# Local layers of four sequences in one pipeline, low-rank and delta layers in one stage, weights fetched once

**Trace summary.** How to read it: one execution, slowest core, us unless ns; L and a number is a source line. 1 busy time by engine, 2 the same in 40 slices (tenths; PEclk the granted TensorE clock), 3 DMA queues, 4 the chain that set the end, 5 groups by cost and what they waited for, 6 DMA issues and landing times. The chain is left out here.

```text
span 4118.9 us, 37254 instructions
## 1 busy us (share of the span) xinstructions
PE 3491.0 (85%) x12292; PEld 1521.2 (37%) x12324; DVE 2634.2 (64%) x3344; ACT 2036.1 (49%) x3557; POOL 1674.7 (41%) x840
## 2 busy tenths in 40 slices
PE   7988996776898899677778999999999997689599
PEld 3433443443343344344423333333333332233233
DVE  4444663443444466344339999999999999545444
ACT  4513552332452355233258777777777776422322
POOL 0002442221000144312129898898888898100000
PEclk9999997887999999878789999999999999989899
DMA  2002000000100200000000000000000000200200
GB/s 63 1 0 72 1 1 10 10 10 10 55 1 0 72 1 1 10 10 10 10 16 0 1 1 0 1 1 0 0 1 1 0 1 6 81 0 0 81 0 5
DMA packets 72084, 55.60 MB, mean 13 GB/s; under 512 B 31220, under 2 KB 61252, under 8 KB 71132
## 3 DMA queue, kind: packets, MB, share of 16 engines
q1 hardware_dynamic: 71900, 53.31, 4.7%
HBM read 42.81 MB, written 3.15 MB: 11 GB/s over the span
## 5 line engine op out<-in xcount | busy, mean ns | idle before, releaser
L1430 POOL TENSOR_TENSOR m_bx<-m_bb,m_dx 128x1024 f32<-128x1024 f32 x384 | 901.3, 2361 | 139.6 <-DVE m_h L1881 121.7
L1881 DVE TENSOR_TENSOR_SCAN m_h<-ps,m_bx 128x512 f32<-128x512 f32 x768 | 895.5, 1207 | 12.4 <-ACT ps L1747 9.7
L1576 PE MATMUL ps<-m_h,ident 128*128 128x512 f32 x1536 | 722.6, 592 | 2.9 <-DVE m_h L1887 2.9
L536 POOL TENSOR_TENSOR s_p<-s_p,s_ri 128x1024 f32<-128x1024 f32 x128 | 242.2, 1893 | 943.4 <-DVE s_ri L711 943.4
L1747 ACT ACTIVATE ps<-m_dl,mw_a 128x512 f32<-128x512 f32 x768 | 520.1, 690 | 178.2 <-DVE m_h L1881 176.2
L1887 DVE TENSOR_TENSOR m_h<-m_h,ps 128x1024 f32<-128x1024 f32 x384 | 468.5, 1220 | 11.6
L1576 PEld LDWEIGHTS ps<-m_h,ident 128*128 128x128 f32 x1536 | 292.7, 191 | 256.3 <-issue 236.1
L1532 PE MATMUL ps<-m_parts,sel 96*128 96x512 bf16 x768 | 288.3, 385 | 104.9 <-DVE m_h L1887 94.1
L456 ACT ACTIVATE fsg<-ps,fba 128x512 f32<-128x512 f32 x128 | 87.9, 687 | 293.6 <-PE ps L427 293.6
L1737 ACT ACTIVATE m_bb<-ps 128x512 f32<-128x512 f32 x384 | 225.7, 588 | 1.8 <-PE ps L1532 1.2
L471 DVE SCALAR_TENSOR_TENSOR fsg<-ps,fbb,fsg 128x512 f32<-128x512 f32 x128 | 96.1, 751 | 192.2 <-ACT fsg L456 192.2
(11 more groups left out here) (370 smaller groups left out, 6103.6 us busy)
## 6 DMA issues: line engine op xcount, KB each, us to landing
c_v<-c_v SPq DMA_DIRECT2D x8, 512.0 KB, 4.7
fwa<-in_L_wa SPq DMA_DIRECT2D x16, 256.0 KB
fwb<-in_L_wb SPq DMA_DIRECT2D x16, 256.0 KB
fwc<-in_L_ffn_w SPq DMA_DIRECT2D x16, 256.0 KB
c_v<-c_v SPq DMA_DIRECT2D x8, 384.0 KB, 5.8
ewa<-in_L_ffn_W SPq DMA_DIRECT2D x16, 128.0 KB, 2.6
ewb<-in_L_ffn_W SPq DMA_DIRECT2D x16, 128.0 KB, 2.7
ewc<-in_L_ffn_W SPq DMA_DIRECT2D x16, 128.0 KB, 2.7
```

Source lines behind the costliest of these rows:

```text
L536: pool.tensor_tensor(pr[:, n % RING, :, :], pr[:, n % RING, :, :], ri[:, n % RING, :, None].to_broadcast([P, 2, S]), ALU.mult).then_inc(s[ ...
L1430: pool.tensor_tensor(m.bx[:, u % DEEP, :, :], m.bb[:, u % DEEP, None, :].to_broadcast([P, ET, S]), m.dx[:, u // NS % 2, :, :], ALU.mult).t ...
L1576: mm = pe.matmul(ps[:, BANK_Y + e, :], k.ident[:, :], m.hh[:, u % RING, e, :], start=False, stop=(u % NS == NS - 1))
L1881: dve.tensor_tensor_scan(m.hh[:, u % RING, e, :], ps[:, BANK_DA + e, :], m.bx[:, u % DEEP, e, :], 0.0, ALU.mult, ALU.add).then_inc(s["h_sb ...
```

**Old kernel.**

| | before |
|---|---|
| median time, us (3 runs) | 4125.56 (4123.36 to 4132.89) |
| the profiled execution, us | 4120.47 |
| its span, us | 4118.9 |
| mean granted clock of TensorE | 0.934 |
| busy, us | PE 3491.0, DVE 2634.2, ACT 2036.1, POOL 1674.7 |
| moved by DMA | 55.60 MB |
| local weights, one fetch (sizes of the DMA list added up) | about 5.0 MB |

**Task.**

```python
x = x + _L0_attn_ref(_layernorm(x), ...)      # attention with a Taylor feature map
x = x + _L0_ffn_ref(_layernorm(x), ...)       # mixture of 8 experts, 2 chosen
x = x + _L1_attn_ref(_layernorm(x), ...)      # softmax attention, 16 heads
x = x + _L1_ffn_ref(_layernorm(x), ...)       # two layers of local attention (window 64) and gated FFN
x = x + _L2_attn_ref(_layernorm(x), ...)      # six mamba blocks
x = x + _L2_ffn_ref(_layernorm(x), ...)       # x @ W.T + b + x @ (up_aux @ (lora_up @ (lora_down @ down_aux))).T
x = x + _L3_attn_ref(_layernorm(x), ...)      # delta scan, below
x = x + _L3_ffn_ref(_layernorm(x), ...)       # mixture of 8 experts, 2 chosen

def _layer(x, wqkv, qs, ksc, wo, lg, lb, w1, b1, w2, b2):     # one local layer, DEPTH = 2
    q, k, v = jnp.split(shift_token(x) @ wqkv, 3, axis=-1)
    q, k = rotary_xpos(l2norm(q) * qs, l2norm(k) * ksc)       # 8 heads of 64
    x = x + local_attention(q, k, v) @ wo
    h = layernorm(shift_token(x)) * lg + lb
    a, g = jnp.split(h @ w1 + b1, 2, axis=-1)
    return x + (a * jax.nn.gelu(g)) @ w2 + b2

def step(h, inp):                                             # delta scan, 16 heads of 8
    q_t, k_t, vsum_t, beta_t = inp
    h = h * beta_t[..., None, None] + (k_t * vsum_t[..., None])[:, :, None, :]
    return h, jnp.einsum('bhj,bhjk->bhk', q_t, h)
# output: layernorm(x + o @ Wo + b_o) * ln_g + ln_b
```

**Patch.**

- The first loop now ends with the softmax stage, which writes its result to x_mid. The local stage stands behind the loop, reads all four sequences from x_mid, and runs one pipeline of eight items: layer 0 of sequences 0 to 3, then layer 1.
- The local weights are fetched once, in a block ahead of the first loop.
- The low-rank and delta stages become one stage for all four sequences, which takes the result of the mamba stage where it lies in SBUF (y_mid is gone), and writes x_mid for each sequence as it is ready.
- The weights of mixture "f" are fetched once, from this new stage; each pass of the last loop reads its two sequences from x_mid, runs mixture "f" and stores.
- In the new stage the four normalisations run sequence by sequence over banks 4 to 7 of PSUM, the bias is added by GpSimd, and the last normalisation has its table of functions loaded once.

The diff, cut to its core (of the new stage the part of ScalarE is left out):

```diff
-def stage_moe(nc, k, name, mo, FT):
+def stage_moe(nc, k, name, mo, FT, g, x_from=None):
...
+            if x_from is not None:
+                @block.sync
+                def _(sp):
+                    sp.dma_start(k.x[:, :, :], x_from[bass.ds(g * GROUP, GROUP), :, :].rearrange("b p s -> p b s")).then_inc(s["x_in"], 16)
+                    sp.wait_ge(s["x_in"], 16)
             @block.tensor
             def _(pe):
+                if x_from is not None:
+                    pe.wait_ge(s["x_in"], 16)
                 ln_tensor(pe, k, s, k.x)
...
-def stage_softmax(nc, k, w, later):
+def stage_softmax(nc, k, w, g_iter, x_mid):
...
-                load_ahead(sp, later)
+                sp.wait_ge(s["x_new"], GROUP)
+                sp.dma_start(x_mid[bass.ds(g_iter * GROUP, GROUP), :, :].rearrange("b p s -> p b s"), k.x[:, :, :]).then_inc(s["x_out"], 16)
+                sp.wait_ge(s["x_out"], 16)
...
+def stage_fetch(nc, later):
+    with nc.Block() as block:
+        @block.sync
+        def _(sp):
+            load_ahead(sp, later)
...
-def stage_local(nc, k, w, wls, g, x_mid):
+def stage_local(nc, k, w, wls, x_mid):
...
-    ITEMS = 2 * GROUP
+    ITEMS = 2 * BATCH
...
         sb = lambda n, sh: mem.enter_context(nc.sbuf_tensor(n, sh, F32))
-        hs = sb("c_hs", [P, GROUP, S])
+        hs = sb("c_hs", [P, BATCH, S])
+        y2 = sb("c_y", [P, GROUP, S])
...
-        ps, y = k.ps, k.y
-        tab = lambda i: tab0 if i < GROUP else k.rot
+        ps = k.ps
+        x = lambda c: (k.x, k.xn)[c // GROUP][:, c % GROUP, :]
+        y = lambda c: (k.y, y2)[c // GROUP][:, c % GROUP, :]
+        tab = lambda i: tab0 if i < BATCH else k.rot
...
             @block.sync
             def _(sp):
+                for c in range(BATCH):
+                    sp.dma_start(x(c), x_mid[c, :, :]).then_inc(s["x_in%d" % c], 16)
                 for i in range(ITEMS):
...
                         pe.wait_ge(s["exp_sb"], 2 * at)
+                    else:
+                        pe.wait_ge(s["xn_ready"], BATCH)
                     for j in range(2):
                         pe.matmul(ps[:, BANK_S + j, :], k.identb[:, :], flat(k.band[:, :, :]), start=True, stop=False, skip_group_check=True)
...
+                for c in range(BATCH):
+                    pe.wait_ge(s["x_in%d" % c], 16)
+                    pe.matmul(ps[:, c, :], k.mean_mat[:, :], x(c), start=True, stop=True).then_inc(s["ln_mean"], 1)
+                for c in range(BATCH):
+                    pe.wait_ge(s["ln_sq"], c + 1)
+                    pe.matmul(ps[:, c, :], k.mean_mat[:, :], k.sq[:, c % GROUP, :], start=True, stop=True).then_inc(s["ln_var"], 1)
                 for layer in range(2):
                     pe.wait_ge(wls[layer].loaded, wls[layer].dmas)
                 pe.wait_ge(s["edge"], 2)
...
+                    dve.tensor_tensor(y(c), x(c), ps[:, c, :], ALU.subtract).then_inc(s["ln_xc"], 1)
                 dve.wait_ge(s["edge"], 2)
                 for layer in range(2):
                     dve.wait_ge(wls[layer].loaded, wls[layer].dmas)
-                for c in range(GROUP):
+                for c in range(BATCH):
+                    dve.wait_ge(s["ln_rstd"], c + 1)
+                    dve.tensor_tensor(y(c), y(c), ps[:, c, :], ALU.mult).then_inc(s["xn_ready"], 1)
                     dve.wait_ge(s["xn_ready"], c + 1)
                     shift(c, "hs_in")
...
                 for c in range(BATCH):
                     sp.dma_start(m.y(c), x_mid[c, :, :]).then_inc(s["x_in%d" % c], 16)
                 for c in range(BATCH):
-                    sp.wait_ge(s["y_new"], CHAINS - BATCH + c + 1)
-                    sp.dma_start(y_mid[c, :, :], m.y(c)).then_inc(s["y_out"], 16)
-                sp.wait_ge(s["y_out"], 16 * BATCH)
+                    sp.wait_ge(s["x_in%d" % c], 16)
             @block.gpsimd
...
-def stage_lowrank(nc, k, w, mw, later, g, x_mid, y_mid):
...
-def stage_delta(nc, k, w):
...
+def stage_mid(nc, k, w, mw, later, x_mid):
+    H, D = 16, 8
+    with ExitStack() as mem, Stage(nc, "x_in wts xb_sb mean0 cen0 sq0 var0 log0 rstd0 y_sb xa_sb mean1 cen1 sq1 var1 log1 rstd1 n1_sb "
+                                   "m1_ps m1_sb m2_ps m2_sb lo_ps lo_sb low_ps xb2_sb mean2 cen2 sq2 var2 log2 rstd2 n2_sb "
+                                   "block0 block_rdy fold_ps fold_sb proj_ps beta_sb vs_sb qs_sb kv_sb g_sb o_sb out_ps r_sb "
+                                   "mean3 cen3 sq3 var3 log3 rstd3 r_norm r_aff x_new x_out") as s:
         sb = lambda n, sh: mem.enter_context(nc.sbuf_tensor(n, sh, F32))
         wt, b = sb("r_w", [P, P]), sb("r_b", [P, 1])
         ld, lu = sb("r_ld", [100, 4]), sb("r_lu", [4, 50])
         da, ua = sb("r_da", [100, P]), sb("r_ua", [50, P])
         m1, m2, lo = sb("r_m1", [4, P]), sb("r_m2", [50, P]), sb("r_lo", [P, P])
         wk, wo, wqt, wvt = [sb(n, [P, P]) for n in ("d_wk", "d_wo", "d_wqt", "d_wvt")]
         wb, cols = sb("d_wb", [P, H]), sb("d_cols", [P, 4])
         blk = sb("d_blk", [P, H, D])
         wqs, wvs = sb("d_wqs", [P, P]), sb("d_wvs", [P, P])
         wbr = sb("d_wbr", [P, H, D])
+        cen, sq, xn = [sb(n, [P, BATCH, S]) for n in ("d_cen", "d_sq", "d_xn")]
+        beta, vs, qs, kv, g, o = [sb(n, [P, 2, S]) for n in ("d_beta", "d_vs", "d_qs", "d_kv", "d_g", "d_o")]
+        r = cen
         ps = k.ps
+        y = lambda c: (k.x, k.y)[c // GROUP][:, c % GROUP, :]
+        x = lambda c: (k.xn, k.xc)[c // GROUP][:, c % GROUP, :]
+        LNB = 4
+        PROJ = 0
         with nc.Block() as block:
             @block.sync
             def _(sp):
+                for c in range(0, BATCH, GROUP):
+                    sp.dma_start((k.xn, k.xc)[c // GROUP][:, :, :], x_mid[c:c + GROUP, :, :].rearrange("b p s -> p b s")).then_inc(s["x_in"], 16)
+                for dst, src in ((wt, w["L2_ffn_W"]), (b, w["L2_ffn_b"]), (ld, w["L2_ffn_lora_down"]), (lu, w["L2_ffn_lora_up"]),
+                                 (da, w["L2_ffn_down_aux"]), (ua, w["L2_ffn_up_aux"]), (wk, w["L3_attn_Wk"]), (wo, w["L3_attn_Wo"]),
+                                 (wqt, w["L3_attn_Wq"]), (wvt, w["L3_attn_Wv"]), (wb, w["L3_attn_Wbeta"]), (cols, w["L3_cols"])):
                     sp.dma_start(dst[:, :], src).then_inc(s["wts"], 16)
+                load_ahead(sp, later)
+                for c in range(BATCH):
+                    sp.wait_ge(s["x_new"], c + 1)
+                    sp.dma_start(x_mid[c, :, :], x(c)).then_inc(s["x_out"], 16)
+                sp.wait_ge(s["x_out"], 16 * BATCH)
             @block.gpsimd
             def _(pool):
                 pool.memset(blk[:, :, :], 1.0).then_inc(s["block0"], 1)
                 pool.wait_ge(s["block0"], 1)
                 pool.affine_select(out=blk[:, :, :], in_=blk[:, :, :], compare_op=ALU.is_ge, fill=0.0, base=0,
...
                 pool.wait_ge(s["block0"], 2)
                 pool.affine_select(out=blk[:, :, :], in_=blk[:, :, :], compare_op=ALU.is_ge, fill=0.0, base=D - 1,
                                    pattern=[[D, H], [0, D]], channel_multiplier=-1).then_inc(s["block0"], 1)
+                pool.wait_ge(s["x_in"], 32)
+                for c in range(BATCH):
+                    pool.tensor_scalar(x(c), x(c), mw.vec[:, 2:3], None, ALU.add).then_inc(s["xb_sb"], 1)
+                pool.wait_ge(s["wts"], 192)
                 pool.tensor_copy(wbr[:, :, :], wb[:, :, None].to_broadcast([P, H, D])).then_inc(s["block_rdy"], 1)
             @block.tensor
             def _(pe):
+                def mean(n, c, src, ready, count):
+                    if ready is not None:
+                        pe.wait_ge(s[ready], count)
+                    pe.matmul(ps[:, LNB + c, :], k.mean_mat[:, :], src, start=True, stop=True).then_inc(s["mean%d" % n], 1)
+                def variance(n, c):
+                    pe.wait_ge(s["sq%d" % n], c + 1)
+                    pe.matmul(ps[:, LNB + c, :], k.mean_mat[:, :], sq[:, c, :], start=True, stop=True).then_inc(s["var%d" % n], 1)
+                for c in range(BATCH):
+                    mean(0, c, y(c), None, 0)
+                pe.wait_ge(s["wts"], 192)
+                pe.matmul(ps[0:4, 0, 0:P], ld[:, :], da[:, :], start=True, stop=True).then_inc(s["m1_ps"], 1)
+                variance(0, 0)
+                variance(0, 1)
+                pe.wait_ge(s["m1_sb"], 1)
+                pe.matmul(ps[0:50, 1, 0:P], lu[:, :], m1[:, :], start=True, stop=True).then_inc(s["m2_ps"], 1)
+                variance(0, 2)
+                variance(0, 3)
+                pe.wait_ge(s["m2_sb"], 1)
+                pe.matmul(ps[:, 2, 0:P], m2[:, :], ua[:, :], start=True, stop=True).then_inc(s["lo_ps"], 1)
+                for c in range(BATCH):
+                    mean(1, c, x(c), "xa_sb", c + 1)
                 pe.wait_ge(s["block0"], 3)
                 pe.wait_ge(s["block_rdy"], 1)
+                pe.wait_ge(s["lo_sb"], 1)
```

(156 more changed lines are left out.)

210 lines of the change are left out of this document (55 added, 155 removed).

**Predicted.** No single engine was taken to bound the kernel where the change acts: chains between engines fill and run empty. Terms -46 + 3 - 47 + 29 + 19 = -42 gave 4083 us, expected within 4058 and 4108.

**Effect.** New time over old: 0.9901, so faster.

| | before | changed |
|---|---|---|
| median time, us (3 runs each) | 4125.56 | 4087.11 (4082.72 to 4089.78) |
| ratio to before, 95% interval | | 0.9901 [0.9878, 0.9925] |
| the profiled execution, us; its span | 4120.47; 4118.9 | 4087.11; 4085.3 |
| moved by DMA, MB | 55.60 | 45.71 |

The change made the kernel about 38 us faster, 0.99% (forecast: 42 us, 4083 us). A second measurement of both, on another chip, gave 0.9914 [0.9896, 0.9931].

The account below looks back on a forecast made before the run.

Parts of the forecast that it names:

- The bytes saved: Second fetches of weights no longer made: said to have been hidden before and so worth nothing.
- The sum: Whole kernel: -46 + 3 - 47 + 29 + 19 = -42 us, so 4083 us.
- The price of a junction: State going out to memory and back between stages: 12.8 us against 3 for a plain one, put at 9.5 more.
- The local stage: Local layers: one pipeline of eight items takes 769 us instead of 815, 46 less, one fill and drain gone.
- the load and the opening normalisation: Ahead of the local layers: normalising four sequences at the opening gives back about 3 us.
- the price of an item: Local layers: one more item in a running pipeline costs 90.6 us, from two items 181.13 us apart.
- Low-rank and delta: These layers merged for four sequences: 83 us instead of 130, 47 less, with TensorE's work 71 us.
- the allowance for waits: Merged low-rank and delta layers: waits for first data and last normalisation leave some 12 us open.
- The start: Ahead of the first input: about 5.0 MB of local weights in the queue, unhidden, cost 19 us at 257 GB/s.
- The junctions: Ahead of the local stage and each of two last mixture stages: 3 x 9.5 = 29 us more.
- The strongest way to a slower end: Merged local layers at a lower granted clock: 10 us more on eight items, about 4163 us; slower given 0.03.

**Why the prediction was right, and which terms were off.**

The cause of the gain: two chains of dependent steps that were run for two sequences at a time, and filled and emptied twice, now run once for four. In the two profiled executions the local layers took 30.2 us less and the low-rank and delta layers 40.4 less; the later start (17.1), the two new junctions ahead of the last mixture stages (15.2) and slower Taylor stages (9.2) gave more than half of it back. Without the merged low-rank and delta stage the kernel took 4110.9 us, and without the merged local stage 4090.0, against 4124.4 for the kernel before: the low-rank and delta half carries the larger part (ratio 0.9924 [0.9906, 0.9943]), the local half the smaller one (0.9973 [0.9959, 0.9986]). The bytes saved, 55.60 to 45.71 MB in all, bring no gain as far as the runs show: with the local weights fetched twice again (50.97 MB), in the softmax stages, the kernel was faster still, 4067.9 us. The second fetch of the weights of mixture "f" was not put back; its two stages and their stores took 432.8 us before and 431.6 after, so little can have hung on it.

**The sum.** Forecast were 42 us less and 4083 us; measured were 38 and 4087 (35 less in a second measurement). The range of 4058 to 4108 held it. That it came so near is in part luck: the two merged parts brought 10 us less than forecast, and 9 us of slower Taylor stages were not in the sum; cheaper junctions (7.5 us) and a cheaper start (1.9) made up for half of that. The price of a junction was also worked out wrongly: 12.8 us less the 3 put for a plain one are 9.8 and not 9.5, and a plain one measures 3.9.

**The local stage.** An item is one layer of one sequence. Forecast was that one pipeline of eight items takes 769 us, and 12 more for the load and the opening normalisation, together 781. It took 784.9 in place of 815.2. One fill of 61 us, one first item of 79 and one drain of 85 are gone, and two items more of some 92 us were put into the running pipeline; the fill that is left is 71 us, since it now loads and normalises four sequences. The step that was off is the price of an item, 90.6 us, taken from the first local stage alone. In the second local stage of the kernel before, the same step of VectorE in the second, third and fourth item stands 93.17 and 90.91 us apart:

```profile
1808.97 0.19 DVE L1250 TENSOR_SCALAR c_qs<-ps 128x32 f32<-128x32 f32 x1 [7.91 <-PE ps L888]
1902.14 0.19 DVE L1250 TENSOR_SCALAR c_qs<-ps 128x32 f32<-128x32 f32 x1 [8.13 <-PE ps L888]
1993.05 0.19 DVE L1250 TENSOR_SCALAR c_qs<-ps 128x32 f32<-128x32 f32 x1 [7.81 <-PE ps L888]
```

The eight-item pipeline in the profiled execution alternates between 91.2 and 93.1, with TensorE granted 0.86 and 0.83 of its clock. Six items at 92.2 are 9.5 us more than the forecast had for them; fill, first item and drain together took 5 us less than it had, so the stage ended 4 us above it.

**Low-rank and delta.** Forecast were 83 us in place of 130, measured were 89.8. The forecast summed TensorE's busy time (71 us) and allowed 12 for waits. TensorE was busy 65.5 us and idle 24.4, so the allowance for waits is the term that was mis-sized. In pieces, before to after: the wait for the first data 24.0 (12.5 and 11.5) to 5.7 us, since it is paid once and the mamba stage's result stays in SBUF; the normalisations and the low-rank layer 56 to 38.1; the delta part 29.2 to 36.0; the last normalisation 21.2 to 10.0. By these pieces running once for four is not the whole gain of this half: the result kept in SBUF (12.5 to 5.7 us) and the single table load told below are parts of the same change, and no run has them apart. The delta part got longer, and that is the step that failed: in the merged stage the mean of a sequence's residual stands in TensorE's order ahead of the next projections, and waits 2.6 us for VectorE in three of four sequences. With the next projections put ahead of that mean, the delta part took 29.7 us and the merged stage 83.2, the time forecast, though with other parts: TensorE busy 62.6 us and idle 20.6.

**The last normalisation** shows what a merge can save beside latency. ScalarE's timeline in the kernel before, first group:

```profile
3598.92 1.28 ACT L2096 ACT_TABLE_LOAD   x1
3600.22 0.69 ACT L2096 ACTIVATE sq<-ps,eps 128x512 f32<-128x512 f32 x1
3600.92 1.28 ACT L2098 ACT_TABLE_LOAD   x1
3602.22 0.63 ACT L2098 ACTIVATE sq<-sq 128x512 f32<-128x512 f32 x1
```

and in the changed kernel:

```profile
3616.87 0.69 ACT L2105 ACTIVATE d_sq<-ps,eps 128x512 f32<-128x512 f32 x1 [0.29 <-PE ps L2041]
3617.59 0.60 ACT L2107 ACTIVATE ps<-d_sq 128x512 f32<-128x512 f32 x1
3618.12 0.67 ACT L2105 ACTIVATE d_sq<-ps,eps 128x512 f32<-128x512 f32 x1
```

Before, each Ln and each Exp after the Sigmoid loads its table again, four loads of 1.28 us for each group of two; one load ahead of all, of a set that holds both functions, leaves none between them. By an estimate from these rows the eight loads, some 1.3 us each, are 10 of the 11 us that this piece got shorter; such a load could have been put ahead in the two smaller stages too, and no run shows that alone. The Trainium skill, "ScalarE: Activation LUTs", section "What ACT_TABLE_LOAD costs", has 1283 ns for the load itself, and the trace agrees with 1.28 us.

**The start.** Forecast were 19 us, for 5.0 MB of local weights that stand in the queue ahead of the first input, at 257 GB/s. It was 17.1: the first copy of the input moved from 17.9 to 35.0 us, and with the weights fetched in the softmax stages it was back at 17.7. The size is near, but the wait lies elsewhere than the forecast put it. SyncE issues the transfers one by one, and in the kernel before it issues the first input at 12.94 us:

```profile
12.94 0.43 SPq L156 DMA_DIRECT2D sq<-in_x  x1
```

In the changed kernel it first issues 33 transfers of local weights, from 12.37 to 28.74 us:

```profile
12.37 0.36 SPq L364 DMA_DIRECT2D lw_v<-in_L_ffn_wqkv  x1
...
28.04 0.70 SPq L364 DMA_DIRECT2D lw_b<-in_L_ffn_b  x2
29.53 0.42 SPq L156 DMA_DIRECT2D sq<-in_x  x1
```

The input's transfer was issued 16.6 us later, and once issued it landed after 4.2 us in place of 3.7. So all but 0.5 us of the wait stands ahead of the issue, and not in the queue. About 7 of the 16.4 us went into 16 transfers of 2 KB or less, which a price by bytes puts at nothing; on the other side the DMA engines were busy for 0.66 to 1.01 of each 4 us of this time, at up to 394 GB/s. The kernel that fetches the weights twice moves 5.26 MB more, which at 257 GB/s would be 20.5 us. How much of the wait is the number of transfers and how much their bytes was not isolated, and no run issues the input first.

**The junctions.** Forecast were three of 9.5 us each, for a write to and a read from memory. The two ahead of the last mixture stages cost 8.5 and 6.7. Ahead of the local stage VectorE stands idle 10.1 us, where it stood 3.3 and 4.1 before, so this one cost 6 to 7. Two others got shorter by 2.4 and 1.3, which was not forecast.

**What was not forecast: the Taylor stages.** They are not touched, and took 3.3 and 5.9 us more. The local weights now hold SBUF through the first loop, so the Taylor tiles lie elsewhere. With nothing changed but these places, in the kernel before, the transfer of t_wk landed 7.3 us after its issue in place of 5.9, and the Taylor stages took 2.3 and 3.9 us more. In every traced kernel with these places it landed after 7.3 to 7.9 us and the stages took 197.9 to 203.5 us; in the two kernels without them, after 5.7 to 6.0 us, with stages of 194.9 to 197.1. In the changed kernel TensorE waits 2.42 us for that transfer and then runs the next matmuls at 1.2 GHz:

```profile
46.24 1.92 PE L254 MATMUL ps<-xn,t_wq 128*128 128x512 f32 x2 [2.42 <-DMA t_wk<-in_L_attn_Wk]
47.96 1.91 PE L254 MATMUL ps<-xn,t_wk 128*128 128x512 f32 x2
```

In the kernel with only the places changed the wait is there, and the same two rows take 1.1 and 1.0 us:

```profile
28.81 1.12 PE L254 MATMUL ps<-xn,t_wq 128*128 128x512 f32 x2 [2.62 <-DMA t_wk<-in_L_attn_Wk]
29.77 1.02 PE L254 MATMUL ps<-xn,t_wk 128*128 128x512 f32 x2
```

So the later landing and about two thirds of the slower stages are shown to come from the places; that the rest, 3 us over both stages, is the clock falling at other points (PEclk 0.96 and 0.95 against 0.97 and 0.98) is read from the traces and was not isolated. Why the places matter to the transfer stays open.

The strongest way to a slower end, a local stage that runs unbroken at a lower clock, did not happen: the granted clock over the stage was 0.83, against 0.81 in the two shorter stages.

**What to carry to other kernels.**

A pipeline of a few items pays for its fill and drain each time it is started. Take the price of one more item from two or more starts of it, since equal items lay between 89.9 and 93.4 us apart in the traces of this case, and compare with the whole stage. A fetch that was hidden is not saved by fetching once, and ahead of the first input it costs the time until the input is issued: look at when the input's transfer is issued as well as at the bytes ahead of it. When stages are merged, look at the order of each engine's work again: a step that waits for another engine should stand behind the next sequence's independent work, which was worth 6.3 us in a 36 us part here.

**What the runs showed of the hardware.**

- The same transfer of 128 KB, which writes pieces of 64 bytes (16 float32 of a head) into SBUF, issued at the same point of the stage, landed 1.4 us later (7.3 in place of 5.9 us) when its destination tile lay at another place in SBUF.
- SyncE took 16.4 us to issue 33 transfers, 0.50 us each on average, and a transfer of 2 KB (lw_sc) took 0.43 us to issue, as long as one of 512 KB (lw_qk, 0.42 us). A transfer of 512 KB that was issued behind them landed 4.2 us after its issue, in place of 3.7.
- In a pipeline whose items have the same count of matmuls, TensorE was granted 0.86 and 0.83 of its clock in turn, and the items took 91.2 and 93.1 us in turn, over six items. The kernel without the merged low-rank and delta stage shows the same, and a second trace of the changed kernel from the third of the six on; with the local weights fetched in the softmax stages, or with the other order in the delta part, the items took 89.9 to 93.4 us without a steady turn.
